# Cross-attention queries in three groups of 12, 20 and 24 tokens instead of two of 26 and 30

### Which function is being tuned?

```python
x = x + gaussian_attention(_layernorm(x))        # 56 tokens; its centres and widths come from an LSTM of 56 steps
x = x + cross_attention(_layernorm(x), ctx)      # ctx: 1500 rows of 128
x = x + routed_ffn(_layernorm(x))                # 4 experts, 512 wide

# LSTM, one step (PE = 20):      g = xg_t + h @ W_hh.T ; c = sig(f)*c + sig(i)*tanh(gg) ; h = sig(o)*tanh(c)
# centres, one after another:    mu_j = w0*mu_(j-1) + w1/s + w2*(j+1)/s
# weights:                       w = exp(-(i/(j+1) - mu_j)^2 / (2 sigma_j^2)) for i <= j, each row scaled to norm 1
# cross-attention:
q = (Q @ WQ).reshape(N, ql, 16, 64); k = (K @ WK).reshape(N, kl, 16, 64); v = (V @ WV).reshape(N, kl, 16, 64)
weights = softmax(einsum('nqhk,nlhk->nhql', q, k) / sqrt(64), axis=3)
attn = einsum('nhqk,nkhv->nqhv', weights, v).reshape(N, ql, 1024)
return attn @ WO + bO
```

### What was edited?

The 56 tokens are cut into three groups for the cross-attention, 12, 20 and 24, in two tiles of 32 and 24 tokens for the rest. The first group has 192 columns, and one slot holds two of its chunks side by side (384 columns, six score matmuls); the other groups have 320 and 384 columns and one chunk in a slot. There are 12 units and 120 slots. 12 LSTM steps run ahead of the first scores; 20 run in rounds 0 to 24 and 24 in rounds 37 to 69. Rounds 24 to 36 have no scores: the second group's self-attention, norm and queries are made there. The third group's are made in rounds 73 to 84. The folding matmuls use the two halves of the rows alternately, into two banks, and begin at step 3 once the first two weight matrices are there. The low parts of the context for three sequences are made on GpSimd instead of VectorE, and the position tables are made with fewer VectorE instructions. The diff, cut to its core:

```diff
-T = (26, 30)
+T = (32, 24)
...
+GT = (12, 20, 24)
+GTILE = (0, 0, 1)
+GFROM = (0, 12, 0)
+GOFF = (0, 12, 32)
+NG = tuple(B * t for t in GT)
+NQ = tuple(H * t for t in GT)
+GROWS = tuple(NT[h] for h in GTILE)
+CPS = (2, 1, 1)
+WIDE = tuple(NQ[g] * CPS[g] for g in range(3))
+QBLOCKS = (2, 4, 4)
+QROWS = tuple(NQ[g] // QBLOCKS[g] for g in range(3))
+HEADS_AT_ONCE = (8, 4, 4)
+Q_DONE = (2, 6, 10)
+UNITS = 3 * B
+UNIT_SLOTS = [CH // CPS[n // B] for n in range(UNITS)]
+FIRST_SLOT = [sum(UNIT_SLOTS[:n]) for n in range(UNITS + 1)]
+SLOTS = FIRST_SLOT[UNITS]
+UNIT_OF = [n for n in range(UNITS) for _ in range(UNIT_SLOTS[n])]
+RING = 20
...
-        STEP_AT = {(2 * n if n < PAIRED else n + PAIRED): T[0] + n for n in range(T[1])}
-        P = T[1] + PAIRED
...
+        SCORE_ROUND = [c if c < FIRST_SLOT[B] else c + GAP for c in range(SLOTS)]
+        SCORES_AT = {k: c for c, k in enumerate(SCORE_ROUND)}
+        UNIT_END = [SCORE_ROUND[last_slot(n)] for n in range(UNITS)]
+        TURN_AT = {UNIT_END[n] + 2: n for n in range(UNITS)}
+        SPREAD_AT = {UNIT_END[n] + 3: n for n in range(UNITS)}
+        SUB_ROUND = [UNIT_END[place(c)[0]] + 4 + place(c)[1] for c in range(SLOTS)]
+        SUB_AT = {k: c for c, k in enumerate(SUB_ROUND)}
+        EXP_AT = {k + 1: c for c, k in enumerate(SUB_ROUND)}
+        WEIGH_AT = {k + 2: c for c, k in enumerate(SUB_ROUND)}
+        END = SUB_ROUND[-1] + 3
...
+        SECOND = SCORE_ROUND[FIRST_SLOT[B]]
+        THIRD = SCORE_ROUND[FIRST_SLOT[2 * B]]
+        P = (None, SECOND - 12, THIRD - 12)
+        STEP_AT = {**{(2 * n if n < PAIRED else n + PAIRED): GT[0] + n for n in range(GT[1])},
+                   **{SECOND + (2 * n if n < 9 else n + 9): GOFF[2] + n for n in range(GT[2])}}
+        F = SUB_ROUND[last_slot(2 * B - 1)] + 7
...
-        FOLD_AT = {6 + n: n for n in range(H)}
-        TABLES_AT = {2 + n: n for n in range(7)}
-        SPLIT_AT = {(7 + 2 * n if n < 8 else 14 + n): n for n in range(PIECES * B)}
-        SPLIT_LATE = [n for t, n in SPLIT_AT.items() if t > T[0] - 2]
...
+        FOLD_AT = {3: (0,), 4: (1,), 5: (2, 8), 6: (3, 9), 7: (4, 10), 8: (5, 11), 9: (6,), 10: (7,)}
+        FOLD_LATE = (12, 13, 14, 15)
+        FOLD_ORDER = [j for t in sorted(FOLD_AT) for j in FOLD_AT[t]] + list(FOLD_LATE)
+        FOLD_BANKS = [((0, 1), (2, 3), (6, 7))[n % 3 if n < 11 else (n - 11) % 2] for n in range(FOLDS)]
...
+        SPLIT_AT = {t: t - 8 for t in range(8, GT[0])}
+        SPLIT_ON_POOL = PIECES * (B - 1)
...
+            def split_lo(n):
+                b, piece = n // PIECES, n % PIECES
+                part = slice(piece * PC, (piece + 1) * PC)
+                pool.wait_ge(s["ctx_hi"], n + 1)
+                g.tensor_tensor(ctxT_lo[b][:, part], ctxT_in[b][:, part], ctxT_hi[b][:, part].bitcast(F32), ALU.subtract).then_inc(s["ctx_lo"], 1)
...
+                if t == T[0]:
+                    pe.wait_ge(s["xT_sb"], 2)
+                    pe.wait_ge(s["tanhg_ready"], T[0])
+                    pe.wait_ge(s["q_lo_done"], Q_DONE[1])
+                    input_part(T[0], S)
...
-            def fold(n):
-                if n == 0:
-                    pe.wait_ge(s["fold_in"], 64)
-                need(pe, "folded_dve" if n % 2 else "folded_act", n // 2 - 1)
-                part, f = slice(DK * (n % 2), DK * (n % 2) + DK), n // 2
-                mm(ps[:, n % 4, 0:D], wqT[part, f, :], wkT[part, f, :], start=True, stop=True)
-                mm(ps[:, n % 4, D:2 * D], wvT[part, f, :], wo_raw[part, f, :], start=True, stop=True).then_inc(s["folded"], 1)
+            def fold(j):
+                at = FOLD_ORDER.index(j)
+                part, f = j // 8, j % 8
+                left, right = ((wqT, wkT), (wvT, wo_raw))[part]
+                if f == 0:
+                    pe.wait_ge(s[f"fold_in{part}"], 32)
+                old = FOLD_BEFORE[at]
+                if old >= 0:
+                    need(pe, "folded_dve" if old % 2 else "folded_act", old // 2 + 1)
+                for half in range(2):
+                    rows = slice(DK * half, DK * half + DK)
+                    m = mm(ps[:, FOLD_BANKS[at][half], 0:D], left[rows, f, :], right[rows, f, :], start=True, stop=True)
+                m.then_inc(s["folded"], 1)
...
+                count = HEADS_AT_ONCE[gq]
+                tokens = group_tokens(gq, xT2[:, GTILE[gq], 0:GROWS[gq]])
+                for n in range(count):
+                    area = ps[:, Q_BANK[gq][which], n * NG[gq]:(n + 1) * NG[gq]].rearrange("p (b t) -> p b t", b=B)
+                    m = mm(area, qk_w[:, count * which + n, :], tokens, start=True, stop=True)
...
-                rows = slice(j * CR, (j + 1) * CR)
-                hi, lo = ctxT_hi[b][:, rows], ctxT_lo[b][:, rows]
-                for i, (cx, q) in enumerate(((hi, q_hi[h][:, b, :]), (hi, q_lo[h][:, b, :]), (lo, q_hi[h][:, b, :]))):
-                    m = mm(score_ps(c), cx, q, start=(i == 0), stop=(i == 2))
+                    need(pe, "maxed", later_count(BEFORE[c]))
+                for part in range(CPS[gq]):
+                    chunk = CPS[gq] * j + part
+                    rows = slice(chunk * CR, (chunk + 1) * CR)
+                    hi, lo = ctxT_hi[b][:, rows], ctxT_lo[b][:, rows]
+                    area = score_ps(c)[:, part * NQ[gq]:(part + 1) * NQ[gq]]
+                    for i, (cx, q) in enumerate(((hi, q_hi[gq][:, b, :]), (hi, q_lo[gq][:, b, :]), (lo, q_hi[gq][:, b, :]))):
+                        m = mm(area, cx, q, start=(i == 0), stop=(i == 2))
...
-                mm(u_ps(n), ctx_nat[unit(n)[1]][0:CR, j, :], kept(c), start=(j == 0), stop=(j == CH - 1)).then_inc(s["weighted"], 1)
+                for part in range(CPS[gq]):
+                    chunk = CPS[gq] * j + part
+                    m = mm(u_ps(n), ctx_nat[b][0:CR, chunk, :], kept(c)[:, part * NQ[gq]:(part + 1) * NQ[gq]], start=(chunk == 0), stop=(chunk == CH - 1))
+                m.then_inc(s["weighted"], 1)
...
-            for t in range(T[0]):
+            for t in range(GT[0]):
...
-            head(0, T[0] - 2, T[0])
-            pe.wait_ge(s["xT_sb"], 2)
-            pe.wait_ge(s["tanhg_ready"], T[0])
-            input_part(T[0], S)
+            head(0, GT[0] - 2, GT[0])
+            for j in FOLD_LATE[:3]:
+                fold(j)
             keep_busy(3, WARM_BANK[0])
             prepare(0, "attend")
-            keep_busy(8, WARM_BANK[0])
+            fold(FOLD_LATE[3])
+            keep_busy(9, WARM_BANK[0])
             prepare(0, "turn")
             keep_busy(2, WARM_BANK[1])
-            for n in range(4):
+            for n in range(2):
...
             for k in range(END):
-                n, j = k // CH, k % CH
                 if k in STEP_AT:
                     lstm_step(STEP_AT[k])
                 beside(k, 0)
-                if j == 1 and 0 < n <= UNITS:
-                    turn_max(n - 1)
-                if k < SLOTS:
-                    scores(k)
-                if j == 2 and 0 < n <= UNITS:
-                    spread_max(n - 1)
+                if k in TURN_AT:
+                    turn_max(TURN_AT[k])
+                if k in SCORES_AT:
+                    scores(SCORES_AT[k])
+                if k in SPREAD_AT:
+                    spread_max(SPREAD_AT[k])
                 beside(k, 1)
-                if k >= WEIGH_LAG:
-                    weigh(k - WEIGH_LAG)
+                if k in WEIGH_AT:
+                    weigh(WEIGH_AT[k])
...
+                if part != 0 and last and gq == 0:
+                    need(dve, "maxed", later_count(c))
+                    need(dve, "turned", n)
+                    v.tensor_tensor(max_round[:, 0:NQ[0]], run_max[:, 0:NQ[0]], run_max[:, NQ[0]:2 * NQ[0]], ALU.max).then_inc(s["merged"], 1)
...
+            fold_out(FOLD_LATE[1])
+            for step in ("norm", "add", "stats", "moments", "variance", "scale"):
+                prepare(0, step)
+            fold_out(FOLD_LATE[3])
+            for piece in range(PIECES):
+                split_last(piece)
```

More of the change, by code:

```diff
@@ L120, in decoder_layer @@
         qk_w, vo_w = fold_w[:, 0], fold_w[:, 1]
[L121 to L124, removed]
+        q_hi = [sb(f"q_hi{g}", [D, B, NQ[g]], F32R) for g in range(3)]
+        q_lo = [sb(f"q_lo{g}", [D, B, NQ[g]], F32R) for g in range(3)]
+        ring = sb("ring", [128, RING, max(WIDE)])
+        run_max = sb("run_max", [CR, max(WIDE)])
         max_round = sb("max_round", [CR, max(NQ)], F32R)
         max_all = sb("max_all", [128, 2, 4], F32R)
-        prob_sum = sb("prob_sum", [CR, 2, max(NQ)])
+        prob_sum = sb("prob_sum", [CR, 2, max(WIDE)])
         last_sum = run_max
@@ L191, in decoder_layer, with unit @@
[L191 to L194, removed]
+        def unit(n):
+            return n // B, n % B
@@ new lines, in decoder_layer @@
+        SUB_ROUND = [UNIT_END[place(c)[0]] + 4 + place(c)[1] for c in range(SLOTS)]
[3 more added lines that the diff above has]
+        END = SUB_ROUND[-1] + 3
```

(171 more changed lines are left out.)

596 lines of the change are left out of this document (300 added, 296 removed).

### Where does the old version spend its time?

One profiled execution on the slowest core, in us unless ns is written; L12 is line 12 of the kernel. 1 busy time (PEld: TensorE's weight loads), 2 busy tenths in 40 slices (PEclk: granted clock), 3 DMA queues, 4 the chain that ended last, 5 costly groups with the idle time before them and its releaser, 6 DMA issues.

```text
span 281.4 us, 4767 instructions; the slowest of 8 cores (275.1 to 281.4 us)
## 1 busy us (share of the span) xinstructions
PE 258.5 (92%) x1489; PEld 185.4 (66%) x1489; DVE 193.1 (69%) x544; ACT 144.7 (51%) x366; POOL 106.7 (38%) x127
## 2 busy tenths in 40 slices
PE   2669999998899999988899899999999999999993
PEld 2357788887586565756678677777766666556642
DVE  2476655535957999798666777866679668894445
ACT  3334554224735656663546667765467657841032
POOL 6200000020003553454453747566467657870101
PEclk9999999999957999999689999999999999999978
DMA  4994337300000000000000000000000000000000
GB/s 118 276 318 137 108 111 215 102 8 1 2 0 0 3 2 0 2 1 2 0 0 0 3 1 0 0 2 0 0 2 2 0 1 2 0 0 0 2 1 16
DMA packets 12700, 10.15 MB, mean 36 GB/s; under 512 B 590, under 2 KB 11646, under 8 KB 12675
## 3 DMA queue, kind: packets, MB, share of 16 engines
q1 hardware_dynamic: 12675, 9.84, 12.0%
HBM read 9.73 MB, written 0.11 MB: 35 GB/s over the span
## 4 chain that ended last, share of the span: by engine, by line
PE 76%; DVE 13%; issue 5%; ACT 2%; DMA 1%; POOL 1%; SPq 0%; DVEq 0%; POOLq 0%
PE ps L537 23%; PE ps L502 20%; PE ps L426 5%; PE ps L436 3%; DVE cell_parts L939 3%; PE ps L588 3%; DVE ring L1052 3%; PE ps L567 3%; PE ps L559 3%; PE ps L442 2%; PE ps L476 2%; PE ps L550 2%; PE ps L451 2%; PE ps L437 2%; DVE run_max L1037 2%
## 5 line engine op out<-in xcount | busy, mean ns | idle before, releaser
L384 POOL TENSOR_TENSOR prob_sum<-prob_sum,ring 125x416 f32<-125x416 f32 (+1 forms) x74 | 84.8, 1146 | 58.5 <-ACT ring L769 55.5
L537 PE MATMUL ps<-ring,ctx_nat 125*128 125x416 f32 (+1 forms) x192 | 88.2, 553 | 0.0
L765 ACT ACTIVATE ring<-ps 125x416 f32<-125x416 f32 (+1 forms) x96 | 51.9, 540 | 34.4 <-PE ps L537 15.3
L1052 DVE TENSOR_TENSOR ring<-ring,ps 125x480 f32<-125x480 f32 (+2 forms) x117 | 61.1, 531 | 0.1
L769 ACT ACTIVATE ring<-ring 125x416 f32<-125x416 f32 (+1 forms) x96 | 54.2, 570 | 5.3 <-DVE ring L1052 5.3
L502 PE MATMUL ps<-q_hi,ctxT_hi 128*125 128x416 f32 (+1 forms) x96 | 54.8, 571 | 1.7 <-DVE q_lo L1014 1.7
L1037 DVE TENSOR_TENSOR run_max<-run_max,ps 125x480 f32<-125x480 f32 (+2 forms) x77 | 45.2, 587 | 8.8 <-PE ps L502 7.8
L537 PEld LDWEIGHTS ps<-ring,ctx_nat 125*128 125x128 f32 x192 | 36.5, 195 | 8.9 <-issue 4.5
L502 PE MATMUL ps<-q_lo,ctxT_hi 128*125 128x416 f32 (+1 forms) x96 | 36.6, 381 | 0.0
L502 PE MATMUL ps<-q_hi,ctxT_lo 128*125 128x416 f32 (+1 forms) x96 | 36.6, 381 | 0.0
L426 PEld LDWEIGHTS ps<-lstm_h,whh 22*20 22x20 f32 x448 | 17.0, 103 | 29.5 <-DVE lstm_h L946 26.2
(11 more groups left out here) (146 smaller groups left out, 316.9 us busy)
## 6 DMA issues: line engine op xcount, KB each, us to landing
ctx_nat<-ctx SPq DMA_DIRECT2D x4, 750.0 KB
ring<-ctxT SPq DMA_DIRECT2D x2, 750.0 KB, 9.4
w_sb<-w SPq DMA_DIRECT2D x1, 1024.0 KB, 12.7
ctx_nat<-ctxT SPq DMA_DIRECT2D x1, 750.0 KB, 11.2
u_sum<-ctxT SPq DMA_DIRECT2D x1, 750.0 KB, 12.9
ring<-wqT SPq DMA_DIRECT2D x1, 512.0 KB, 4.1
ring<-wkT SPq DMA_DIRECT2D x1, 512.0 KB, 5.8
ring<-wvT SPq DMA_DIRECT2D x1, 512.0 KB, 7.2
```

The lines of the kernel that those rows point to most:

```text
L384: g.tensor_tensor(summed, kept(c - 1) if j == 1 else summed, kept(c), ALU.add).then_inc(s["prob_added"], 1)
L537: mm(u_ps(n), ctx_nat[unit(n)[1]][0:CR, j, :], kept(c), start=(j == 0), stop=(j == CH - 1)).then_inc(s["weighted"], 1)
L765: a(kept(c), score_ps(c), ACT.Copy).then_inc(s["copied"], 1)
L1052: m = v.tensor_tensor(kept(c)[:, cols], kept(c)[:, cols], ps[0:CR, max_ps(n), cols], ALU.subtract)
```

### How long did it take before?

| | |
|---|---|
| time, median of 3 runs | 282.87 us (282.26 to 285.0) |
| profiled execution, span of the slowest core | 281.4 us (cores: 275.1 to 281.4) |
| PE (matmul) | 258.5 us busy, 92% |
| PEld (weight load) | 185.4 us, 66% |
| DVE (VectorE) | 193.1 us, 69% |
| ACT (ScalarE) | 144.7 us, 51% |
| POOL (GpSimd) | 106.7 us, 38% |
| chain that ended last | PE 76%, DVE 13%, issue 5%, ACT 2% |

### Faster or slower?

Slower: a run takes 14.8% more time than it did.

The kernel after takes 325.38 us in the median (324.93 to 325.7), the kernel before 283.31 us. The ratio is 1.148, with a 95% interval of 1.143 to 1.153: 42 us slower. It lies outside the predicted range of 276 to 295 us. In some executions, whatever the kernel, the cores of one die are slower than the others at a lower clock; all three of the kernel before with halved matmuls, further down, are of this kind, so they are read core by core.

The account below looks back on a forecast made before the run. TensorE was taken to bound the rounds, the serial LSTM the stretch before and the early rounds. 283 minus 15, plus 26, minus 10 gave 284 us, plus a little: 285 us predicted, range 276 to 295.

Parts of the forecast that it names:

- earlier start: Before the rounds: first scores at 47 to 52 us instead of 65.0, 13 to 18 us saved, 15 in the sum.
- more TensorE work behind the first scores: After the first scores: scoring 8 us, four more units 5, LSTM steps 5, input part 2, third preparation 6; 26 in all.
- stalls that could be filled: Early LSTM rounds: about 15 us of stalls before, VectorE busy 16.45 of 20 us; 10 us expected back.
- The prices of the scores at full clock: Score matmuls in the rounds: 0.33 us for a chunk of 192 columns, 0.53 for 320, 0.61 for 384; 8 us more.
- The rounds without scores: Rounds where the second preparation has only weighing beside it: a little added to the 284 us sum.
- The second preparation's chain: In the rounds that make no scores: some 13 us, with only weighing beside it.

Follow-up runs that it names:

- the dense entry: The kernel after with 16 idle-filling matmuls of 512 columns ahead of the first group's query matmuls and 16 behind them: 325.8 us in one execution.

### Why was the prediction wrong?

It said 285 us and came to 325. Its sum was: 283 us, less 15 for an earlier start, plus 26 for more TensorE work behind the first scores, less 10 for stalls that could be filled.

**The main cause.** In the first group's rounds TensorE ran at 1.2 GHz for some 75 us (48 to 123 us), and this is an estimated 24 to 30 us of the 42. These rounds alternate six matmuls of 192 columns, each with its own weight load, with four weighing instructions of 192 columns and a small LSTM step. Two runs show that the clock and not the amount of work is the cause. With the first group's score matmuls made 384 columns wide and as many as before, twice the columns, the kernel took 308.5 us instead of 325.4. With 60 dense matmuls of 512 columns added ahead of the unchanged narrow ones it took 312.6. In both every core had the full clock from 76 to 100 us, where seven of the eight cores of the kernel after had half of it throughout. The kernel after shows the same by itself: on the one core whose clock came back at 98 us a round of the same instructions took 1.79 us instead of 3.19. The kernel before, with its first group's score matmuls only cut into two of 208 columns, agrees: it rose from 283.3 to 309.2 us, while the one of its cores that kept the full clock finished in 276.0.

The size is an estimate from three readings. With half as many score matmuls, each twice as wide, the time fell by 23.6 us; at full clock three such matmuls take 0.72 us in a round and six of 192 columns 0.64 to 0.83, so little work was left out, and the clock was still at 0.50 for some 14 us of these rounds. With the 60 matmuls added it fell by 12.8 us although they fill 17.3 us of the chain of waits; that makes 30 us at most, since without them other waits could show. And the rounds from 61.2 to 116.4 us, shortened from 3.19 to 1.79 each, would take 24 us less.

**The step that failed: all prices were taken at full clock.** At half clock the six score matmuls of a slot take 1.50 us and the weighing 1.33 instead of 0.67. The prediction did see the clock at 0.80 in one stretch of the kernel before, named it beside the stalls, and counted on that stretch to give 10 us back; it gave the clock no term of its own. Until 87 us TensorE has only scores and LSTM steps there, and the change has more such rounds with narrower matmuls. In the kernel before the clock falls at 78 us and comes back at 88, just after the weighing of 416 columns begins (a score triple goes from 1.33 to 0.76 us). In the kernel after, with weighing of 192 columns, it came back at 98 us on one core and at 120 us or later, after these rounds, on the others. Why it came back on that core and not on the others is open.

**The earlier start: right.** Predicted 47 to 52 us, measured 49.3, from 65.0. The folding on alternate halves of the rows fell from 1.15 to 0.75 us.

**The prices of the scores at full clock: near.** Three score matmuls of 320 columns were priced at 0.53 us and take 0.44 at full clock; of 384 columns 0.61, and they take 0.53. That is (0.09 + 0.08) x 48 = 8 us less work than predicted. A chunk of 192 columns was priced at 0.33 us. At full clock it takes 0.32 with the dense work added (0.64 for six matmuls) and 0.42 in the kernel after itself (0.83 for six), which is up to 0.09 x 48 = 4 us more.

**The stalls that were to be filled: they were not.** The 10 us rested on VectorE having been the limit (16.45 of 20 us). It did fall to 8.82, but beside a TensorE at half clock. With half as many score matmuls, each twice as wide, and the clock back at 1.00, VectorE was busy 17.59 of 20 us (75 to 95 us): once TensorE is fast, VectorE is near its limit again.

**The rounds without scores: much too cheap.** The second preparation's chain was put at some 13 us. From the first of the matmuls that start it (116.4 us) to the second group's first scores (141.3 us) it took 24.9 us. The chain of waits after, in the middle of it:

```profile
125.65 1.00 POOL prob_sum L462
...
127.12 1.01 POOL prob_sum L462
...
128.26 1.00 POOL prob_sum L462
129.26 0.52 POOL rstd L382
```

GpSimd's additions of the probabilities, 1.0 us each, stand in program order ahead of the two small powers that the layer norm waits for; weighing, query matmuls, the LSTM's input part, an LSTM step and the spread sums stand in TensorE's order ahead of the scores. With half as many score matmuls, each twice as wide, the clock was 1.00 from before this stretch until about 113 us, and it still took 24.3 us (92.7 to 117.0), so the half clock did not make it:

```profile
92.70:117.01 24.31, 20.00 (x138) 17.55 (x138) 14.12 (x41) 8.75 (x24) 10.38 (x12) 0.92 0.00 1
```

With the dense work added, where the clock was 0.50 in the middle of it, it took 27.0 us. The stretch is some 12 us longer than was put down for that chain. Not all of that is lost, as weighing that the sum counts elsewhere goes on beside it (TensorE is recorded idle for 3.0 of the 24.9 us in the kernel after); no run took it apart.

**A part of the same cause, not tested.** In the second group's first rounds, with scores of 320 columns and no weighing, the clock was 0.50 again (140 to 163 us; six matmuls 1.89 us). The kernel before has its like at 78 to 88 us, less than half as long. At most it costs an estimated 8 us: 16 chunks, each 0.5 us above the 0.44 of full clock.

**What adds up.** From 285 to 325 are 40 us, and the prices at full clock and the start came out some 5 us better than predicted, so 45 us are to be accounted for. The clock in the first group's rounds is 24 to 30 of them. The other 15 to 21 lie among the stalls that did not come back (10), the rounds without scores (up to 12) and the clock in the second group's first rounds (up to 8). What each of these is worth was not measured.

The Trainium skill, "TensorE: Matmul & The Clock Gate", section "What's actually happening", says that the half clock is the default and that activity of TensorE releases it. The two levels are seen here, and the added dense work did release the clock; recorded busy time did not, as from 80 to 100 us the kernel after shows 20.00 of 20 us busy at a clock of 0.50. Its table in "Why this matters for your kernels" puts the drops inside a kernel down to idle gaps between bursts of matmuls. Here the measurement decides otherwise. The clock of the kernel after fell at 47.9 us, at the end of 10 us without a gap in TensorE's records, the last 3.5 of them filled by query matmuls of 48 columns:

```profile
38.00:48.00 10.00, 10.00 (x63) 9.69 (x62) 7.79 (x11) 3.62 (x8) 6.99 (x7) 0.99 0.36 104
```

### What carries over to other kernels?

Before cutting a TensorE-bound stage into narrower matmuls, look at the granted clock of the stage and of its nearest likeness in the kernel before, and price the stage at both clocks; a busy share of 92% or of 100% says nothing about which of the two is granted. Where matmuls of some 200 columns with a weight load each fill a long stretch, expect that the clock may not come back once it has fallen; wide work in the same rounds is worth more than its own time. A chain that is moved beside other work waits in the queues it shares, here by the trace GpSimd's and TensorE's, so the time that it took alone is too low a price.

### What was not expected of the hardware?

- TensorE can be recorded as busy almost all the time and run at 1.2 GHz for 67 us: 66.14 of 67.10 us (49.3 to 116.4 us) at a clock of 0.50.
- Adding work made a kernel faster: 60 matmuls of 512 columns more, 325.4 to 312.6 us; twice the columns in 144 matmuls, 325.4 to 308.5 us.
- A full clock at the start of such a stretch need not last: with the dense entry it held for 8 us (54.6 to 62.5 us), into a wait of TensorE's of 1.6 us.
- The same program with the same narrow matmuls can keep the clock on one core and lose it on its neighbours in one execution: 276.0 us at 0.994 and 306.5 us at 0.863. In the kernel after one core got the clock back at 98 us, in the same instructions in which the others stayed at 0.50.
